# Thirty pieces of expert weights move from the token stage into the scan, and the stages between get more buffers

**Profiler page.** How to read it: one execution, slowest core, us unless ns; L and a number is a source line. 1 busy time by engine, 2 the same in 40 slices (tenths; PEclk the granted TensorE clock), 3 DMA queues, 4 the chain that set the end, 5 groups by cost and what they waited for, 6 DMA issues and landing times. The chain is left out here.

```text
span 1495.5 us, 28569 instructions
## 1 busy us (share of the span) xinstructions
PE 1055.8 (71%) x9131; PEld 706.7 (47%) x9131; DVE 1046.0 (70%) x2260; ACT 736.5 (49%) x1444; POOL 485.2 (32%) x590
## 2 busy tenths in 40 slices
PE   4637787774299996685756968266579995389991
PEld 2222223224166563353544754144456664378881
DVE  3969999987555554557977754788758887645552
ACT  4666555542276562215445742144348886234440
POOL 0064777762244435531001100000036665232204
PEclk9558999995599998798987979688669997589996
DMA  6600000001255554212000000000023331122214
GB/s 201 234 12 1 0 0 1 0 1 50 71 135 171 162 142 153 64 43 85 1 1 1 1 1 0 0 0 0 0 73 115 115 115 44 52 56 66 64 49 121
DMA packets 47761, 89.79 MB, mean 60 GB/s; under 512 B 8225, under 2 KB 34502, under 8 KB 46790
## 3 DMA queue, kind: packets, MB, share of 16 engines
q1 hardware_dynamic: 40434, 67.16, 14.5%
q0 software_dynamic: 6912, 18.88, 5.0%
q10 hardware_dynamic: 288, 2.10, 0.5%
HBM read 72.07 MB, written 16.04 MB: 59 GB/s over the span
## 5 line engine op out<-in xcount | busy, mean ns | idle before, releaser
L1197 POOL TENSOR_TENSOR scan_ch<-scan_hs,scan_ct 128x452 f32<-128x452 f32 x128 | 143.4, 1141 | 72.4 <-DVE scan_hs L1307 59.5
L1220 PE MATMUL scan_py<-scan_ch,ident 128*128 128x452 f32 x256 | 131.5, 604 | 40.6 <-POOL scan_ch L1197 30.9
L1307 DVE TENSOR_TENSOR_SCAN scan_hs<-scan_abar,scan_bx 128x452 f32<-128x452 f32 x128 | 132.9, 1078 | 0.7 <-ACT scan_abar L1269 0.5
L2234 DVE TENSOR_SCALAR m3x_a<-m3x_ph,m3x_b 128x128 f32<-128x128 f32 x184 | 49.7, 343 | 69.8 <-ACT m3x_ah L2212 67.8
L1220 PEld LDWEIGHTS scan_py<-scan_ch,ident 128*128 128x128 f32 x256 | 41.2, 194 | 111.6 <-POOL scan_ch L1197 100.7
L1269 ACT ACTIVATE scan_abar<-ssm_dt,ssm_a 128x448 f32<-128x448 f32 x128 | 80.8, 638 | 23.7 <-DVE scan_hs L1307 22.3
L2212 ACT ACTIVATE m3x_ah<-m3x_ph,m3x_b 128x128 f16<-128x128 f32 x184 | 49.9, 382 | 66.0 <-PE m3x_ph L463 62.0
L3156 POOL TENSOR_TENSOR mha_prob_lo<-mha_prob,mha_prob_hi 113x452 f16<-113x452 f32 x64 | 65.7, 1049 | 37.9 <-ACT mha_prob_hi L3325 37.9
L461 PE MATMUL m3x_ph<-m3x_xb,m_w_hi 128*128 128x128 f16 x368 | 74.4, 224 | 3.3 <-DVE m3x_al L2245 2.8
L462 PE MATMUL m3x_ph<-m3x_xb,m_w_hi 128*128 128x128 f16 x368 | 74.5, 224 | 0.0
L463 PE MATMUL m3x_ph<-m3x_xb,m_w_lo 128*128 128x128 f16 x368 | 74.4, 223 | 0.0
(11 more groups left out here) (698 smaller groups left out, 3784.2 us busy)
## 6 DMA issues: line engine op xcount, KB each, us to landing
mha_wbuf<-m3w SPq DMA_DIRECT2D x32, 512.0 KB, 3.6
tok_wbuf<-m0w SPq DMA_DIRECT2D x15, 768.0 KB, 5.0
m0x_b<-m0b SPq DMA_DIRECT2D x57, 128.0 KB
m_out<-m0x_yo SPq DMA_DIRECT2D x57, 128.0 KB
m3x_b<-m3b SPq DMA_DIRECT2D x23, 128.0 KB, 3.0
m_out<-m3x_yo SPq DMA_DIRECT2D x23, 128.0 KB
m_rows<-m0r_parts SPq DMA_DIRECT2D x4, 448.0 KB
m_rows<-m3r_parts SPq DMA_DIRECT2D x4, 448.0 KB
```

Source lines behind the costliest of these rows:

```text
L1197: pool.tensor_tensor(ch[r][:], hs[r][:], ct[n % 2][:], ALU.mult).then_inc(weighed, 1)
L1220: pe.matmul(py[c][:, 0:GT], core.ident[:], ch[u % R][:], start=n == 0, stop=n == NS - 1).then_inc(summed, 1)
L1307: dve.tensor_tensor_scan(hs[u % R][:], abar[c][:, 0:GT], bx[u % R][:], 0.0, ALU.mult, ALU.add).then_inc(scanned, 1)
L2234: ins = dve.tensor_scalar(act32[p][:, f, :], ph[p][:, f, :], b1[p][:, 0, f:f + 1], 0.0, ALU.add, ALU.max)
```

**Starting point.**

| what | value |
|---|---|
| median of three runs | 1495.65 us (1490.55 to 1497.99) |
| profiled execution, its own time | 1497.22 us |
| its span in the trace | 1495.5 us |
| mean granted TensorE clock | 0.846 |
| PE busy | 1055.8 us (71%) |
| DVE busy | 1046.0 us (70%) |
| ACT busy | 736.5 us (49%) |
| POOL busy | 485.2 us (32%) |

**Reference program.**

```python
# tokens: patches (16, 36, 768)
h = silu(patches @ W1 + b1) @ W2 + b2
h = concatenate([h, txt], axis=1)                    # (16, 113, 256)
# layer 0, attention: x = layernorm(h)
xn = layernorm(x) * gamma + beta
dt = softplus(xn @ W_dt.T + b_dt)
A  = -exp(A_log)                                     # (256, 16)
B_in, C_in = xn @ W_B.T, xn @ W_C.T
for t in time:                                       # 16 states for each feature
    s = exp(dt[t] * A) * s + dt[t] * B_in[t] * xn[t]
    y[t] = sum_n C_in[t, n] * s[n]
h = h + y + D_param * x
# layer 0, ffn: 15 experts, 3 picked for each token, fc1_w (15, 512, 256), fc2_w (15, 256, 256)
a = gelu(g) * xh * geglu_mult[e];  y_e = a @ fc2_w[e].T + fc2_b[e]
```

**Change tried.** The token stage splits five of the 15 experts, two ahead of the first hidden unit and one ahead of each of the others; the embedding loop holds token copies only. The bias b2 is added by DVE in the copy instead of by two matmuls, and the text is loaded behind the experts. In the next stage each group has a buffer of its own, the waits for the skip vector and for gamma and beta are separate, and the weights of the stage after it are loaded there. The inputs stage has two sets of banks for the step sizes. In the scan the other ten experts are loaded and split in 30 pieces of 128 x 512, one for every two states: ACT makes the high half and then scales the buffer in place, POOL subtracts. An unused function is removed.

```diff
 def stage_tokens(nc, core, d, m):
+                sp.dma_start(b2[:].rearrange("p a n -> p (a n)"), d["b2"].to_broadcast([LP, D])).then_inc(consts, 16)
+                mw.load_small(sp)
+                for n in range(m.steps - m.late):
+                    mw.load(sp, step_at(n))
                 sp.dma_start(core.h[LP:L, :, :], d["txt"]).then_inc(text, 16)
-                mw.load_small(sp)
-                steps(sp, m.steps, lambda at: mw.load(sp, at))
...
+        BEFORE = (2, 3, 4, 5)
+                made = 0
                 for n, (c, s) in enumerate(units):
+                    for made in range(made, BEFORE[n]):
+                        mw.high(act, step_at(made))
+                    made = BEFORE[n]
                     act.wait_ge(hid_ready, n + 1)
...
-                act.wait_ge(mw.ready, 2)
-                steps(act, m.steps, lambda at: mw.high(act, at))
...
+                mw.scale_small(dve)
+                made = 0
                 for n, (c, s) in enumerate(units):
+                    for made in range(made, BEFORE[n]):
+                        mw.low(dve, step_at(made))
+                    made = BEFORE[n]
                     dve.wait_ge(g_high, n + 1)
...
-                steps(dve, m.steps, step)
-                for j in range(m.steps, NB):
-                    copy_tokens(At(0, j))
+                for j in range(NB):
+                    p = j % 2
+                    dve.wait_ge(emb_ready[p], j // 2 + 1)
+                    dve.scalar_tensor_tensor(core.h[0:LP, j:j + 1, :], emb[p][0:LP, :].unsqueeze(1), 1.0 / WS, b2[:],
+                                             ALU.mult, ALU.add).then_inc(emb_free[p], 1)
...
-                        pe.matmul(emb[j][0:LP, :], core.ones16[0:1, 0:LP], b2_hi[:], start=False, stop=False)
-                        pe.matmul(emb[j][0:LP, :], core.ones16[0:1, 0:LP], b2_lo[:], start=False,
-                                  stop=True).then_inc(emb_ready[j], 1)
...
-def stage_norm_twice_features(nc, core, d, skip, gam, bet, full):
+def stage_norm_twice_features(nc, core, d, skip, gam, bet, ssm):
-        xr = [st.sb(f"xr{u}", [L, GB, D]) for u in range(2)]
+        xr = [st.sb(f"xr{g}", [L, GB, D]) for g in range(NG)]
...
-                sp.dma_start(skip.skip[:], d["d_param"].partition_broadcast(L)).then_inc(landed, 16)
-                sp.wait_ge(landed, 48)
+                sp.dma_start(skip.skip[:], d["d_param"].partition_broadcast(L)).then_inc(skip_landed, 16)
+                for dst, name in ((ssm.wd_f, "w_dt"), (ssm.wb_f, "w_bc"), (ssm.b_dt, "b_dt"), (ssm.a_log, "a_log")):
+                    sp.dma_start(dst[:], d[name]).then_inc(weights_landed, 16)
+                sp.wait_ge(weights_landed, 64)
...
                 act.wait_ge(eps_set, 1)
-                act.wait_ge(landed, 48)
                 deviations(0)
                 for b in BY_SCALAR[0:3]:
                     normalise(b)
+                act.wait_ge(affine_landed, 32)
+                high(0)
+                deviations(1)
                 for b in range(0, 2):
                     once(b)
-                high(0)
-                deviations(1)
+                high(1)
+                for b in BY_SCALAR[3:6]:
+                    normalise(b)
                 for b in range(2, 6):
                     once(b)
...
-                for b in (10, 11):
+                for b in (10, 11, 13, 14, 15):
                     normalise(b)
                 low(1)
-                for b in (13, 14, 15):
-                    normalise(b)
...
 def stage_ssm_inputs(nc, core, d, ssm, skip):
-        pd = [st.ps(f"pd{j}", [128, 512]) for j in range(2)]
+        pd = [[st.ps(f"pd{u}{c}", [128, 512]) for c in range(KC)] for u in range(2)]
...
-                        need(pe, pd_lin, i * 2)
-                        need(pe, pd_abs, i * 2)
+                        need(pe, pd_lin, (i - 1) * 2)
+                        need(pe, pd_abs, (i - 1) * 2)
...
 def stage_ssm_scan(nc, core, ssm, m, d):
+                for t in range(late.pieces):
+                    late.load(sp, t)
...
                             pool.tensor_tensor(ch[r][:], hs[r][:], ct[n % 2][:], ALU.mult).then_inc(weighed, 1)
+                        if n % 2 == 1 and (q * NS + n) // 2 < late.pieces:
+                            late.low(pool, (q * NS + n) // 2)
...
                         if n == 1 and behind:
                             copy_out(q - 1)
+                        if n % 2 == 0 and (q * NS + n) // 2 < late.pieces:
+                            late.split(act, (q * NS + n) // 2)
...
+class LatePieces:
+    COLS, DEPTH = 512, 3
...
+    def load(self, sp, t):
+        e, part = self.m.E - self.m.late + t // 3, t % 3
+        need(sp, self.lo_done, t - self.DEPTH + 1)
+        sp.dma_start(self.buf[t % self.DEPTH][:], self.d[self.m.name + "w"][:, e, part * self.COLS:(part + 1) * self.COLS]
+                     ).then_inc(self.landed[t % self.DEPTH], 16)
+
+    def scale(self, act, t, out, sem):
+        e, buf = self.m.E - self.m.late + t // 3, self.buf[t % self.DEPTH]
+        if t % 3 < 2:
+            act.activation(out, buf[:], ACT.Copy, scale=WS).then_inc(sem, 1)
+            return
+        for f in range(self.m.FH):
+            cols = slice(f * D, (f + 1) * D)
+            ins = act.activation(out[:, cols], buf[:, cols], ACT.Identity, scale=self.m.gain[:, e, f:f + 1])
+        ins.then_inc(sem, 1)
+
+    def split(self, act, t):
+        act.wait_ge(self.landed[t % self.DEPTH], t // self.DEPTH * 16 + 16)
+        self.scale(act, t, self.place(t, self.m.w1_hi, self.m.w2_hi), self.hi_done)
+        act.wait_ge(self.hi_done, t + 1)
+        self.scale(act, t, self.buf[t % self.DEPTH][:], self.scaled)
+
+    def low(self, pool, t):
+        pool.wait_ge(self.scaled, t + 1)
+        pool.tensor_tensor(self.place(t, self.m.w1_lo, self.m.w2_lo), self.buf[t % self.DEPTH][:],
+                           self.place(t, self.m.w1_hi, self.m.w2_hi), ALU.subtract).then_inc(self.lo_done, 1)
```

More of the change, by code:

```diff
@@ L494, in stage_tokens @@
         w2_hi, w2_lo = st.sb("w2_hi", [128, KC, D], F16), st.sb("w2_lo", [128, KC, D], F16)
-        b2_hi, b2_lo = st.sb("b2_hi", [1, D], F16), st.sb("b2_lo", [1, D], F16)
+        b2 = st.sb("b2", [LP, 1, D])
         b1 = st.sb("b1", [128, KC])
@@ L512, in stage_tokens @@
             ("w2", d["w2"], w2_hi[:].rearrange("p c n -> p (c n)"), w2_lo[:].rearrange("p c n -> p (c n)")),
-            ("b2", d["b2"], b2_hi[:], b2_lo[:]),
         ])
         units = [(c, s) for c in range(KC) for s in range(2)]
+        BEFORE = (2, 3, 4, 5)
+        step_at = lambda n: At(n // 4, n % 4)
         with nc.Block() as block:
@@ L532, in _ @@
                 w_act(act)
-                act.wait_ge(consts, 16)
+                act.wait_ge(consts, 32)
+                act.wait_ge(mw.ready, 2)
+                made = 0
                 for n, (c, s) in enumerate(units):
+                    for made in range(made, BEFORE[n]):
+                        mw.high(act, step_at(made))
+                    made = BEFORE[n]
                     act.wait_ge(hid_ready, n + 1)
@@ L541, in _ @@
                                    ACT.Copy).then_inc(g_high, 1)
-                act.wait_ge(mw.ready, 2)
-                steps(act, m.steps, lambda at: mw.high(act, at))
+                for n in range(made, m.steps - m.late):
+                    mw.high(act, step_at(n))
             @block.vector
@@ L551, in _ @@
                                       g_hi[:, c, s * HP:(s + 1) * HP], ALU.subtract).then_inc(g_split, 1)
[L552 to L562, removed]
-                steps(dve, m.steps, step)
-                for j in range(m.steps, NB):
-                    copy_tokens(At(0, j))
+                dve.wait_ge(consts, 32)
+                for j in range(NB):
[3 more added lines that the diff above has]
+                                             ALU.mult, ALU.add).then_inc(emb_free[p], 1)
+                    if made + j < m.steps - m.late:
+                        mw.low(dve, step_at(made + j))
             @block.tensor
@@ L585, in _ @@
                         for k in range(KC):
-                            mm3(pe, emb[j][0:LP, :], g_hi[:, k, tok], g_lo[:, k, tok],
-                                w2_hi[:, k, :], w2_lo[:, k, :], k == 0, False)
-                        pe.matmul(emb[j][0:LP, :], core.ones16[0:1, 0:LP], b2_hi[:], start=False, stop=False)
-                        pe.matmul(emb[j][0:LP, :], core.ones16[0:1, 0:LP], b2_lo[:], start=False,
-                                  stop=True).then_inc(emb_ready[j], 1)
+                            last = mm3(pe, emb[j][0:LP, :], g_hi[:, k, tok], g_lo[:, k, tok],
+                                       w2_hi[:, k, :], w2_lo[:, k, :], k == 0, k == KC - 1)
+                        last.then_inc(emb_ready[j], 1)
 def stage_norm_stats(nc, core, name, src):
@@ L628, in norm_moments @@
     dve.tensor_tensor(var[:], var[:], m2o, ALU.add).then_inc(var_ready, 1)
```

(130 more changed lines are left out.)

**Forecast.** Before the scan the kernel was taken as bound stage by stage, by each stage's last engine, in the scan by DVE; 16.5 + 4.6 + 3 - 1 = 23 us gained gave 1472.5 us, range 1461 to 1485.

**Outcome.** New time over old: 0.9829, so faster.

The kernel takes 1470.9 us (median of eight runs, 1465.85 to 1472.03) against 1495.43 us measured beside it: a ratio of 0.9829, 95% interval 0.9808 to 0.985. The profiled execution took 1472.9 us, its span is 1471.1 us, and the mean granted TensorE clock 0.848.

What follows compares the result with a forecast made beforehand.

Steps and rivals of the forecast that it cites:

- Token stage: Embedding loop without expert splits: starts 4 us later at 36 us, sixteen tokens take 17 us, end at 53 us, 16.5 us gained.
- Normalising stage: Stage after the tokens: 3.6 us from the skip vector wait and about 1 us from the buffer per group, 4.6 us gained.
- the wait for the skip vector: Normalising stage: ACT waited 6.09 us for it although the deviations need only the variance; separating it gives 3.6 us.
- the buffer per group: Normalising stage: a buffer of its own for each group gives about 1 us.
- Inputs stage: Stage before the scan: earlier weight loads give 1.5 us and doubled banks 1.5 us more, 3 us gained.
- the weights loaded a stage earlier: Inputs stage: TensorE started only at 106.32 us, behind weights loaded and split there; earlier loads give 1.5 us.
- the doubled banks: Inputs stage: two sets of banks for the step sizes give 1.5 us.
- Scan: Scan with 30 pieces: POOL at 5.6 of 6.1 us per pair of states, ACT about 5.2 us; 1 us lost.
- The way to the other side: Scan: POOL or ACT pass each piece's 1.1 us on, 30 pieces add 33 us, end at 1505 us; chance of slower 0.04.

**Why the prediction was right, and where a step of it failed.**

The forecast was 1472.5 us (1461 to 1485), and 1470.9 us came out. The main cause is that ten experts left the embedding loop, above all the splitting of their weights on VectorE (DVE): with all 15 experts split in the token stage again and the scan left without pieces, the kernel takes 1490.28 us, and the stage behind the tokens begins at 67.03 us instead of 48.88 us, 18.2 us later, where the token stage had gained 20.9 us. Some 4 of the 18.2 us are a wait for a transfer that stands behind the text in that kernel.

That the total came so close is partly luck: the token stage gained 4.4 us more than forecast and the inputs stage 3 us less, and the two nearly cancel.

- **Token stage: 16.5 us forecast, 20.9 us measured.** The mechanism was right: the loop was bound by VectorE, busy for 35.6 of its 37.2 us. The term was mis-sized twice. The embedding begins at 34.6 us, not 36, since the five splits, 10.3 us of VectorE's time, mostly fit into waits for the hidden units. And sixteen tokens take 13.9 us, not 17: the granted clock is 0.88 over the loop, where it was 0.62 while TensorE waited for VectorE. A token costs 0.87 us, near the low end of the 0.7 to 1.3 us that was given for it. What was not seen is that the transfers stood close behind: with ten experts only loaded there and not split, the stage ends 5.9 us later and the kernel takes 1477.5 us. That the loads left too was part of the gain.
- **Normalising stage: 4.6 us forecast, 4.1 us measured.** The deviations come 3.6 us sooner after the stage's start, as reckoned from the wait for the skip vector; what else changed there, the buffer per group among it, gave 0.5 us instead of 1; it was not run alone, so its share is not shown.
- **Inputs stage: 3 us forecast, nothing measured. This step failed.** It put 1.5 us on the weights loaded a stage earlier, as TensorE began only after weights were loaded and split. The load was hidden, but the split was not limited by it. VectorE's low half of the first weight starts 1.95 us after the stage's table load now and 3.42 us after it before, and ends 0.5 us behind POOL's cast of the selectors both times: it takes 3.49 us now, and took 2.01 us. With the cast put behind the split the two low halves take 0.69 and 0.42 us and TensorE starts 3.9 us sooner; but the scan starts only 1.1 us sooner, and the kernel, at 1471.45 us, is no faster beyond the measurement: VectorE's later work then meets that of GpSimd (POOL) and stretches by 2.75 us, and all of it is in its instructions with both tensors in SBUF (eight of one kind go from 817 to 968 ns, eight of another from 613 to 810 ns), none in those that read a PSUM bank (677 and 678 ns, 674 and 676 ns).

  The other 1.5 us, for the doubled banks, was a wait of TensorE's, and from the first matmul on VectorE had 18.3 us of work in 23.4 us before and after. With one set of banks put back this part takes 24.15 us, so the banks were worth 0.75 us, half of their 1.5. Against the kernel before, which took 23.44 us with one set, that does not show, as a slower start took it back. VectorE idled 0.7 us less ahead of the additions that make the step sizes (1.4 us before, 0.7 us after), and 0.7 us more ahead of its reading of TensorE's products (3.2 us before, 3.9 us after): the first sixth of the part ran at a granted clock of 0.60 before and 0.50 after, the second at 1.00 and 0.92. In the kernel with all 15 experts split early, which has the doubled banks too, these sixths ran at 0.63 and 1.00, and the part takes 22.64 us. Why the clock was lower there after the change is open.
- **Scan: 1 us lost by forecast, 1.3 us measured.** Two states take VectorE 6.1 us, and POOL with a piece 5.7 us. The way to the other side that was named, that POOL passes each piece's 1.1 us on to the scan, did not come, but it was near: with a second subtraction for each piece the scan grows by 16 us and the kernel takes 1487.72 us.

VectorE itself lost nothing to the new work on POOL in the scan: its scan takes 1078 ns before and after, its product 609 and 610 ns. Both read one operand from PSUM and one from SBUF. The low half of a weight in the inputs stage reads two from SBUF, and waited. The Trainium skill, SBUF — State Buffer, sections Who interferes with whom and Summary: rules for kernel authors, has the rule for both: a VectorE instruction with at most one SBUF input, outside its two-port modes, does not contend with GpSimd, and one with two SBUF inputs contends with a GpSimd instruction that reads SBUF, the later one being blocked until the earlier is through. This case's trace agrees: the low half ends at 79.88 us, 0.54 us after the cast that began before it ends at 79.34 us.

**What to carry to other kernels.**

Work that fills the limiting engine of a short stage can be nearly free in a later stage, if it goes to engines that are not the limit there: VectorE bound both stages here, and the subtraction moved from it to GpSimd. Reckon each engine's time in one period of that stage, and stop where the next engine fills up (5.7 of 6.1 us was nearly free, 6.9 us was not). When a wait names an instruction as its end, ask whether that instruction is long by itself: here the same one took 0.69 or 3.49 us, depending on what GpSimd did. Moving that GpSimd work to another place moves the collision as well, unless it lands beside instructions that do not collide.

**What the runs showed of the hardware.**

The collision of GpSimd with VectorE looks like a wait and not like a slower rate: under a cast of 3.60 us the same VectorE instruction took 2.01 us when it began late in the cast, 3.49 us when it began early, and 0.69 us without it. In each of the first two cases it ended 0.54 us after the cast. It showed only in VectorE instructions with both tensors in SBUF: beside GpSimd's products two of them took 2.91 us instead of 1.15 us, and one that reads a PSUM bank took 0.68 us either way. The clock also moved with the balance of the engines: in the embedding loop the granted clock was 0.62 while TensorE waited for VectorE between tokens, 0.58 with ten experts back in the loop, and 0.88 where TensorE was busy for 13.16 of 13.90 us.
